# A three-block language tower on one core: the start-up waits and the order of the first loads are rearranged

## The chip, the cores and the metric

The kernel runs on one core of a Trainium2 chip. Time is the device time of one execution in microseconds (us); the profile is one execution of it recorded by the hardware profiler. TensorE is called PE, VectorE DVE, ScalarE ACT, GpSimd POOL and SyncE SP, as in the profile.

## What is computed

64 sequences of 128 tokens go through three blocks, each 192 wide. The first reads an embedding row per token, adds a table of positions, and runs a transformer layer; the second is an energy-style attention; the third sends each token to two of eight experts. Cut to what matters:

```python
x = emb[tokens] + _pos_encoding(L, D, emb.dtype)              # block 1, 64 x 128 tokens, D = 192
q = heads(x @ wq + bq); k = heads(x @ wk + bk); v = heads(x @ wv + bv)      # 12 heads of 16
weights = softmax(einsum('bhqd,bhkd->bhqk', q, k) / sqrt(dh))
attn_out = einsum('bhqk,bhkd->bhqd', weights, v) @ wo + bo
h1 = layer_norm(x + attn_out, gamma1, beta1)
h  = layer_norm(h1 + relu(h1 @ w1 + b1) @ w2 + b2, gamma2, beta2)
h  = h + attention_energy(_layernorm(h), Wq, Wk, betas)        # block 2, 12 heads
h  = h + top2_experts(_layernorm(h), router_w, w1, w2)         # block 3, 8 experts of 512
```

## The kernel before

One tile is one sequence: 128 tokens on the partitions. Tile `t` passes through the stages of blocks 1 and 2 and through the router in a software pipeline: every engine runs `body(i)` for i = 0 to 70, and `at(i, skew, stage)` calls a stage for tile `i - skew`. The order inside each engine's `body` is written out by hand, and the engines meet only through semaphores. After tile 63 comes the expert phase, 136 slots of 128 rows each.

The change touches only what comes ahead of, and in, pass 0.

- `SP` issues the loads. `tok` (the token numbers) comes first, then the nine loads of `CONSTS`, all on the count `consts_in`: `ident` (for transposes by PE), `hmask`, `betas`, `bqk`, `pe` (position table), `counts`, `tri`, `w_qkv` and `rows` (seven row vectors copied to all partitions). Then it waits until POOL has the zero rows ready (`zeros_ready`) and writes them to five spare places in HBM (`regions`, and `out` four times, count `spare_out`). Then come the eight loads of `LATE` (weights of the later stages, count `late_in`), and after `x_ready` the two expert weight tensors `m1` and `m2` (the trace calls both `m_sb<-in_m`, 3072 KB each). Only then does it store results.
- `POOL` gathers the embedding rows of a tile (`gather`, an indirect DMA into `xg`), adds the positions (`embed`, into `x`, count `x_ready`), and adds the positions plus `bo` (`res`, into `h_ring`). There is one `xg`: `gather(t)` waits for `res(t - 1)`. Ahead of pass 0 it issues `gather(0)`, clears several buffers (eight counts on `setup` in all), waits for `consts_in` and for DVE, makes `pebo_sb`, and completes the zero rows.
- `PE` transposes `x` in `xT`. ACT copies that from PSUM in `cxT`. Then PE multiplies by `wqkv_sb` (`qkv`), DVE brings out queries, keys and values, and PE makes the scores (`s`). `xT(t)` for t > 0 waits for ACT's exponentials of tile t - 1 (`p0_ready`).
- `ACT` in front of its first copy waits for `consts_in`, `zeros_ready` and for all five writes of zero rows (`spare_out`). Its first instruction is a table load.
- `DVE` turns token numbers into gather indices, waits for `consts_in`, and makes the masks and running tables (eleven counts on `mask_step`).

The waits that ACT drops have other keepers: SP waits for `spare_out` ahead of the expert phase, ACT for `zeros_ready` there too.

Of the kernel before, what the change touches and what calls it, by code (L numbers as in the profile page):

```python
# [6 lines left out]
ACT = mybir.ActivationFunctionType  # L7
# [6 lines left out]
P = 128  # L14
# [25 lines left out]
U = 4  # L40
# [6 lines left out]
def tower_kernel(nc, tok, emb, pe, ident, hmask, w_qkv, bqk, rows, wo, w1, b1, w2, wa, betas, wqk,  # L47
                 rw, m1, m2, tri, counts, tile_no, out, regions):
    ctx = ExitStack()
    with ctx:  # L50
        def sb(name, shape, dt=F32):
            return ctx.enter_context(nc.sbuf_tensor(name, shape, dt))

        def sem(name):
            return ctx.enter_context(nc.semaphore(name))
# [4 lines left out]
        pe_sb = sb("pe_sb", [P, D])  # L60
        id_sb = sb("id_sb", [P, P])
        mask_sb = sb("mask_sb", [P, RH])
        maska_sb = sb("maska_sb", [P, RH])
        maskb_sb = sb("maskb_sb", [P, 2, RH])
        betas_sb = sb("betas_sb", [P, 2])
        wqkv_sb = sb("wqkv_sb", [P, 4 * P + 2 * D])
        bqk_sb = sb("bqk_sb", [P, 3])
        rows_sb = sb("rows_sb", [P, len(ROWS), D])
# [11 lines left out]
        half_sb = sb("half_sb", [P, 1])  # L80
# [10 lines left out]
        counts_sb = sb("counts_sb", [P, 2 * E + K + SPARE])  # L91
# [28 lines left out]
        hid = sb("hid", [P, FM, P])  # L120
# [40 lines left out]

        imp = sb("imp", [P, E])
        rinv = sb("rinv", [P, E])
        until = [sb(f"until{n}", [P, 2 * E]) for n in range(4)]
# [54 lines left out]


        tok_in = sem("tok_in")
        consts_in = sem("consts_in")
        late_in = sem("late_in")
        moe_in = sem("moe_in")
        setup = sem("setup")
        tok_step = sem("tok_step")
        tok_fixed = sem("tok_fixed")
        mask_step = sem("mask_step")  # L230
        zeros_ready = sem("zeros_ready")
        filled_out = sem("filled_out")
        spare_out = sem("spare_out")
# [133 lines left out]
        def later(n):  # L367

            return not isinstance(n, int) or n > 0
# [10 lines left out]
        def slot_tiles(eng, body):  # L380

            for n in range(U):
                body(0, n)
            with eng.Fori(1, SLOTS // U - 1) as g:
                for n in range(U):
                    body(g, n)
            for n in range(U):
                body(SLOTS // U - 1, n)

        def at(i, skew, stage):  # L390

            if 0 <= i - skew < T:
                stage(i - skew)

        def hrow(t):

            return h_ring[:, t % RING, :]
# [2 lines left out]

        CONSTS = [(id_sb[:], ident), (mask_sb[:], hmask), (betas_sb[:], betas), (bqk_sb[:], bqk), (pe_sb[:], pe),
                  (counts_sb[:], counts), (hid[:, 0, :], tri), (wqkv_sb[:], w_qkv), (rows_sb[:], rows)]
        LATE = [(wo_sb[:], wo), (w1_sb[:], w1), (b1_sb[:], b1), (w2_sb[:], w2), (wa_sb[:], wa),
                (wqk_sb[:], wqk), (rw_sb[:], rw), (tile_no_sb[:], tile_no)]

        @block.sync
        def _(sp):
            sp.dma_start(tok_sb[:], tok).then_inc(tok_in, 16)  # L410
            for dst, src in CONSTS:
                sp.dma_start(dst, src).then_inc(consts_in, 16)

            sp.wait_ge(zeros_ready, 3)
            sp.dma_start(regions[E * R:E * R + SPARE * P, :].rearrange("(s p) w -> p s w", p=P),
                         zero_rows[:]).then_inc(spare_out, 16)
            for n in range(U):
                sp.dma_start(out[TOKENS + 2 * n * P:TOKENS + 2 * (n + 1) * P, :].rearrange("(s p) d -> p s d", p=P),
                             zero_rows[:, 2 * n:2 * n + 2, 0:D]).then_inc(spare_out, 16)
            for dst, src in LATE:  # L420
                sp.dma_start(dst, src).then_inc(late_in, 16)
            sp.wait_ge(x_ready, 1)
            sp.dma_start(m1_sb[:], m1).then_inc(moe_in, 16)
            sp.dma_start(m2_sb[:], m2).then_inc(moe_in, 16)

            def store_h2(t):
                sp.wait_ge(h2_ready, t + 1)
                if t > 0:
                    sp.wait_ge(h2_out, 16 * t)
                sp.dma_start(out[bass.ds(t * P, P), :], hrow(t)).then_inc(h2_out, 16)  # L430

            for t in range(T):
                store_h2(t)

            sp.wait_ge(zeros_ready, 3)
            sp.wait_ge(filled_out, 1)
            for e in range(0, E, 2):
                end = sp.value_load(filled_tab[0:1, e:e + 1], min_val=e * R, max_val=e * R + T * P)
                sp.dma_start(regions[bass.ds(end, P), :], zero_rows[:, e, :]).then_inc(zeros_out, 16)


            sp.wait_ge(spare_out, 16 * (1 + U))
            sp.wait_ge(scattered, 16 * K * T)
            sp.wait_ge(zeros_out, 16 * E)
            sp.wait_ge(table_ready, 2)

            def load_rows(g, n):
                j = U * g + n
                first = sp.value_load(first_tab[0:1, bass.ds(j, 1)], min_val=0, max_val=E * R + (SPARE - 1) * P)
                if later(g):  # L450
                    sp.wait_ge(xe_ps, j - U + 1)
                    sp.wait_ge(dest_ready, j - U + 1)
                sp.dma_start(xr[:, n, :], regions[bass.ds(first, P), :]).then_inc(xr_in[n], 16)

            slot_tiles(sp, load_rows)
            for n in range(2):
                sp.wait_ge(added[n], 16 * (SLOTS // 2))
# [3 lines left out]
        def _(pool):  # L461
# [85 lines left out]
            pool.memset(vpad[:], 0.0).then_inc(setup, 1)  # L547
            pool.memset(pads[:], 0.0).then_inc(setup, 1)
            pool.memset(zero_rows[:], 0.0).then_inc(setup, 1)
            pool.wait_ge(setup, 8)  # L550
            pool.wait_ge(consts_in, 16 * len(CONSTS))
            pool.wait_ge(mask_step, 3)
# [5 lines left out]
            def body(i):  # L558
                if i > 0:
                    at(i, 0, gather)  # L560
                at(i, 4, eps2)
                at(i, 5, norq2)
                at(i, 4, pow2)
                at(i, 6, ids)
                at(i, 0, embed)
                at(i, 0, res)
                at(i, 3, h1b)
                at(i, 3, pow1)
                at(i, 4, spr20)
                at(i, 2, pow0)  # L570
                at(i, 1, norm2)
                at(i, 7, sc1)
                at(i, 7, sc0)
                at(i, 5, eps3)
                at(i, 5, pow3)

            pool.wait_ge(zeros_ready, 3)
            tiles(body)

            def add_results(g, n):  # L580
# [21 lines left out]

        @block.tensor
        def _(pe_):
            pe_.wait_ge(consts_in, 16 * len(CONSTS))
            pe_.wait_ge(setup, 8)

            pe_.wait_ge(mask_step, 11)
            def transposed_pair(dst, src):
                pe_.transpose(dst[:, 0:P], src[:, 0:P], id_sb[:])  # L610
                return pe_.transpose(dst[:, P:2 * P], src[:, DT:D], id_sb[:])
# [186 lines left out]
            def rank(t):  # L798
# [2 lines left out]
                pe_.matmul(RANK, tri_bf[:], chosen_sum[:], start=True, stop=True)  # L801
                pe_.matmul(COUNT, ones_bf[:], chosen_sum[:], start=True, stop=True).then_inc(rank_ps, 1)

            def body(i):
                if i == 1:
                    pe_.wait_ge(late_in, 16 * len(LATE))
                at(i, 5, a)
                at(i, 0, xT)
                at(i, 6, rank)
                at(i, 4, s2)  # L810
                at(i, 1, pT1)
                at(i, 1, pT0)
                at(i, 5, u)
                at(i, 1, pT2)
                at(i, 2, h1T)
                at(i, 0, qkv)
                at(i, 4, tok)
                at(i, 1, o)
                at(i, 2, ff1)
                at(i, 0, s)  # L820
                at(i, 1, yy)
                at(i, 4, p2T2)
                at(i, 5, x2nT)
                at(i, 4, p2T1)
                at(i, 3, xnT)
                at(i, 2, ff2)
                at(i, 4, p2T0)
                at(i, 5, lg)
                at(i, 3, qk2)

            tiles(body)


# [63 lines left out]

        @block.scalar
        def _(act):
            act.wait_ge(consts_in, 16 * len(CONSTS))  # L900
            act.wait_ge(zeros_ready, 3)
            act.wait_ge(spare_out, 16 * (1 + U))

            def copy(dst, src):
                return act.activation(dst, src, ACT.Copy)  # L905
# [156 lines left out]
        def _(dve):  # L1062
# [6 lines left out]
            dve.tensor_scalar(idx_sb[:], tok_sb[:], 0.0, float(V - 1), ALU.max, ALU.min).then_inc(tok_fixed, 1)  # L1069
            dve.wait_ge(consts_in, 16 * len(CONSTS))  # L1070
            dve.wait_ge(setup, 8)
# [526 lines left out]
```

## Time and profile before

| | us |
|---|---|
| median of 3 runs | 1861.0 |
| lowest, highest | 1860.18, 1864.68 |
| profiled execution, its own time | 1863.8 |
| profiled execution, span | 1862.0 |
| PE busy | 1759.5 |
| DVE, ACT, POOL busy | 1356.6, 1111.0, 978.1 |

The span runs from the first to the last recorded instruction; the device time also holds 1.8 us around it. Busy time says how much work an engine has, not whether others wait for it. For this the views of waits, of the chain that ended last and of the single instructions in order of time are read.

### The profile page before, as it was taken

How to read it: one execution, taken by the hardware profiler on the slowest of the kernel's cores; microseconds unless marked ns; L12 is line 12 of the kernel's file. 1: busy time of each engine (PE TensorE's matmuls, PEld its weight loads, DVE VectorE, ACT ScalarE, POOL GpSimd, SP SyncE). 2: the span in 40 equal slices, each digit the busy share in tenths (PEclk: the TensorE clock that was granted, in tenths of full speed). 3: DMA queues.
4: the chain of work that ended last, by engine and by line, in shares of the span. 5: the costliest groups of instructions: out<-in, count | busy, mean ns of one | idle time of the engine just before them, and what ended most of it. 6: DMA issues, size and time to landing. Idle time of an engine off the chain costs nothing.

```text
span 1862.0 us, 51545 instructions
## 1 busy us (share of the span) xinstructions
PE 1759.5 (94%) x17042; PEld 1501.7 (81%) x17042; DVE 1356.6 (73%) x4649; ACT 1111.0 (60%) x4626; POOL 978.1 (53%) x1313
## 2 busy tenths in 40 slices
PE   3899999999999999999999999999758999999997
PEld 2688888888888888888888888888657888888886
DVE  1588888888888888888888888887655555555564
ACT  1578778778778778777777777777512222222221
POOL 2345555555555555555554554554325555555555
PEclk9899999999999999999999999999879999999999
DMA  7000000000000000000000000000023334333333
GB/s 250 8 11 19 26 21 19 25 21 19 26 21 20 26 21 20 26 21 19 25 21 19 26 22 19 26 21 15 25 58 56 57 57 59 56 58 59 56 58 43
DMA packets 63808, 67.79 MB, mean 36 GB/s; under 512 B 9857, under 2 KB 59522, under 8 KB 63362
## 3 DMA queue, kind: packets, MB, share of 16 engines
q0 software_dynamic: 28800, 32.85, 10.8%
q1 hardware_dynamic: 34242, 32.05, 5.7%
q8 instruction: 112, 1.84, 0.4%
q14 instruction: 78, 0.64, 0.1%
q10 hardware_dynamic: 576, 0.41, 0.1%
HBM read 30.02 MB, written 35.27 MB: 35 GB/s over the span
## 4 chain that ended last, share of the span: by engine, by line
PE 69%; DMA 14%; POOL 5%; issue 4%; POOLq 4%; DVE 2%; ACT 1%; SPq 1%; DVEq 0%; ACTq 0%
DMA out<-prob,dest 13%; PE ps L660 10%; PE ps L645 10%; PE ps L721 7%; PE ps L706 5%; PE ps L686 3%; PE ps L785 3%; POOLq L584 3%; PE ps L710 3%; PE ps L771 3%; PE ps L776 2%; POOL out L595 2%; POOL ptick_sb L593 2%; PE ps L610 2%; PE ps L692 2%
## 5 line engine op out<-in xcount | busy, mean ns | idle before, releaser
L914 ACT ACTIVATE prob<-ps,nmax 128x128 f32<-128x128 f32 x1536 | 546.0, 406 | 19.8 <-DVE nmax L1109 19.8
L914 ACT ACTIVATION_READ_ACCUMULATOR prob<-ps,nmax 128x1 f32 x1536 | 379.1, 247 | 0.0
L1043 ACT ACTIVATE prob<-ps 128x512 f32<-128x512 f32 x136 | 81.3, 598 | 358.9 <-PE ps L862 358.9
L1109 DVE TENSOR_REDUCE nmax<-ps 128x8 f32<-128x1024 f32 (+1 forms) x256 | 242.4, 947 | 51.7 <-PE ps L645 51.6
L595 POOL DMA_INDIRECT out<-prob,dest x136 | 217.6, 1600 | 49.1 <-issue 46.4
L660 PE MATMUL ps<-id_sb,prob 128*128 128x128 f32 x1536 | 233.1, 283 | 9.5 <-DVE prob L1120 4.1
L660 PEld LDWEIGHTS ps<-id_sb,prob 128*128 128x128 f32 x1536 | 179.9, 144 | 49.6 <-issue 39.2
L496 POOL TENSOR_TENSOR sd<-mv,half_sb 128x1 f32<-128x1 f32 x64 | 35.3, 552 | 346.3 <-DVE mv L1175 346.3
L858 PE MATMUL ps<-prob,w_now 128*128 128x128 f32 x1088 | 152.6, 284 | 23.2 <-DVE w_now L1436 21.4
L858 PEld LDWEIGHTS ps<-prob,w_now 128*128 128x128 f32 x1088 | 136.5, 193 | 43.5 <-DVE w_now L1436 37.5
L1120 DVE TENSOR_TENSOR prob<-prob,rsum 128x1024 f32<-128x1024 f32 x128 | 158.9, 1242 | 4.2
L905 ACT ACTIVATE probT<-ps 128x512 f32<-128x512 f32 x192 | 110.6, 609 | 84.7 <-PE ps L660 84.7
L593 POOL TENSOR_TENSOR ptick_sb<-half_sb 128x1 f32<-128x1 f32 x136 | 46.1, 339 | 185.9 <-DMA out<-prob,dest 116.8
L721 PE MATMUL ps<-w_sb,hid 128*128 128x192 f32 x768 | 139.8, 332 | 0.0
L721 PEld LDWEIGHTS ps<-w_sb,hid 128*128 128x128 f32 x768 | 123.1, 190 | 7.1 <-issue 0.2
L905 ACT ACTIVATE prob2T<-ps 128x512 f32<-128x512 f32 x192 | 116.9, 609 | 15.6 <-PE ps L660 15.5
L955 ACT ACTIVATE hid<-ps,b_sb 128x128 f32<-128x128 f32 x192 | 56.7, 367 | 95.0 <-PE ps L712 95.0
L483 POOL TENSOR_TENSOR prob<-prob,rsum 128x512 f32<-128x512 f32 x64 | 66.6, 1041 | 84.3 <-DVE rsum L1133 84.3
L474 POOL TENSOR_TENSOR x<-xg,pe_sb 128x192 f32<-128x192 f32 x64 | 83.5, 1304 | 39.8 <-DMA xg<-in_emb,idx_sb 39.7
L706 PE MATMUL ps<-h1T_sb,w_sb 128*128 128x128 f32 x768 | 102.6, 283 | 0.0
L706 PEld LDWEIGHTS ps<-h1T_sb,w_sb 128*128 128x128 f32 x768 | 90.5, 191 | 12.5 <-issue 12.5
L862 PE MATMUL ps<-prob,w_now 64*128 64x128 f32 x1088 | 98.3, 300 | 0.0
(234 smaller groups left out, 4908.6 us busy)
## 6 DMA issues: line engine op xcount, KB each, us to landing
probT<-regions SPq DMA_DIRECT2D x136, 100.5 KB, 1.9
m_sb<-in_m SPq DMA_DIRECT2D x2, 3072.0 KB, 15.8
out<-h_ring SPq DMA_DIRECT2D x64, 96.0 KB, 1.6
out<-prob,dest POOLq DMA_INDIRECT x136
regions<-xs,slot POOLq DMA_INDIRECT x128
w_sb<-in_w SPq DMA_DIRECT2D x2, 576.0 KB
xg<-in_emb,idx_sb POOLq DMA_INDIRECT x64, 3.4
regions<-zero_rows SPq DMA_DIRECT2D x1, 804.0 KB, 5.0
```

Source lines behind the costliest of these rows:

```text
L474: pool.tensor_tensor(x[:], xg[:], pe_sb[:], ALU.add).then_inc(x_ready, 1)
L595: pool.indirect_dma_start(out, bass.IndirectOffsetOnAxis(ap=dest[n][:, 0:1], axis=0), yo[:, n % 2, :], None, compute_op=ALU.add).then_inc( ...
L645: mm = pe_.matmul(dst[:, o:o + RH * P], (q if m < 4 else mix)[rows, :], (k_lo if m < 4 else k_hi)[rows, :, :].rearrange("p h n -> p (h n)" ...
L660: mm = pe_.transpose(dst[:, n * P:(n + 1) * P], src[:, 4 * part + n, :], id_sb[:])
L706: pe_.matmul((FA if m < h else FB)[:, m % h * P:(m % h + 1) * P], w1_sb[:, m * P:(m + 1) * P], lo if m < h else hi, start=(m % h == 0), st ...
L721: mm = pe_.matmul(ZZ, hid[:, m, :], w2_sb[:, m, :], start=(m == 0), stop=(m == FM - 1))
L858: pe_.matmul(ps[:, 2 * s + m % 2, m // 2 * P:(m // 2 + 1) * P], w1_now[:, s, m * P:(m + 1) * P], xeT[:, s, m % 2 * P:(m % 2 + 1) * P], sta ...
L862: mm = pe_.matmul(ps[:, 2 * s + m % 2, m // 2 * P:(m // 2 + 1) * P], w1_now[r:r + DT, s, EI + m // 2 * P:EI + (m // 2 + 1) * P], xeT[r:r + ...
L905: return act.activation(dst, src, ACT.Copy)
L914: e = act.activation(dst[:, h, :], src[:, h * P:(h + 1) * P], ACT.Exp, bias=nm[:, h:h + 1], accum_out=ls[:, h:h + 1])
L1109: return dve.tensor_reduce(dst[:, h0:h1], src[:, h0 * P:h1 * P].rearrange("p (h n) -> p h n", n=P), AX.X, ALU.max, negate=True)
L1120: return dve.tensor_tensor(buf[:, h0:h1, :], buf[:, h0:h1, :], rs[:, h0:h1, None].broadcast_to([P, h1 - h0, P]), ALU.mult)
```

## The change

`pe` and `ident` leave `CONSTS` for a list `FIRST` with a count of its own, `first_in`, and are issued right behind `tok`. `w_qkv` is now first in `CONSTS`. `LATE` is issued ahead of SP's wait for the zero rows. POOL's `embed(0)` and PE's `xT(0)` stand ahead of the waits for `consts_in`, `setup` and `mask_step` and wait for `first_in` instead. ACT waits only for one `setup` count, runs an exponential on one column (`warm_sb`, whose result nothing reads), and has no other wait ahead of `cxT(0)`.

```diff
-        CONSTS = [(id_sb[:], ident), (mask_sb[:], hmask), (betas_sb[:], betas), (bqk_sb[:], bqk), (pe_sb[:], pe),
-                  (counts_sb[:], counts), (hid[:, 0, :], tri), (wqkv_sb[:], w_qkv), (rows_sb[:], rows)]
+        FIRST = [(pe_sb[:], pe), (id_sb[:], ident)]
+        CONSTS = [(wqkv_sb[:], w_qkv), (bqk_sb[:], bqk), (mask_sb[:], hmask), (betas_sb[:], betas),
+                  (counts_sb[:], counts), (hid[:, 0, :], tri), (rows_sb[:], rows)]
...
             sp.dma_start(tok_sb[:], tok).then_inc(tok_in, 16)
+            for dst, src in FIRST:
+                sp.dma_start(dst, src).then_inc(first_in, 16)
             for dst, src in CONSTS:
                 sp.dma_start(dst, src).then_inc(consts_in, 16)
+            for dst, src in LATE:
+                sp.dma_start(dst, src).then_inc(late_in, 16)
 
             sp.wait_ge(zeros_ready, 3)
...
-            for dst, src in LATE:
-                sp.dma_start(dst, src).then_inc(late_in, 16)
             sp.wait_ge(x_ready, 1)
...
             pool.memset(zero_rows[:], 0.0).then_inc(setup, 1)
+            pool.wait_ge(first_in, 16 * len(FIRST))
+            embed(0)
             pool.wait_ge(setup, 8)
             pool.wait_ge(consts_in, 16 * len(CONSTS))
...
-                at(i, 0, embed)
+                if i > 0:
+                    at(i, 0, embed)
...
-            pe_.wait_ge(consts_in, 16 * len(CONSTS))
-            pe_.wait_ge(setup, 8)
-
-            pe_.wait_ge(mask_step, 11)
+            pe_.wait_ge(first_in, 16 * len(FIRST))
...
+            xT(0)
+            pe_.wait_ge(consts_in, 16 * len(CONSTS))
+            pe_.wait_ge(setup, 8)
+            pe_.wait_ge(mask_step, 11)
+
...
-                at(i, 0, xT)
+                if i > 0:
+                    at(i, 0, xT)
...
-            act.wait_ge(consts_in, 16 * len(CONSTS))
-            act.wait_ge(zeros_ready, 3)
-            act.wait_ge(spare_out, 16 * (1 + U))
+            act.wait_ge(setup, 1)
+            act.activation(warm_sb[:], half_sb[:], ACT.Exp)
```

The changed source is ten lines longer, so that line 610 of before is line 615 of the changed kernel, 905 is 915, and 474 is 479.

SP's queue from the last constant to the first expert tensor, before (`w_sb` stands for `w1_sb` and `w2_sb`, `m_sb` for `m1_sb`; in brackets the semaphores waited for):

```order
L412 DMA rows_sb<-in_rows 128x1344
L415 DMA regions<-zero_rows 128x8x201 [waits zeros_ready]
L418 DMA out<-zero_rows 128x2x192 x4
L421 DMA wo_sb<-in_wo 128x384
L421 DMA w_sb<-in_w 128x1152
L421 DMA b_sb<-in_b 128x6
L421 DMA w_sb<-in_w 128x1152
L421 DMA wa_sb<-in_wa 128x640
L421 DMA wqk_sb<-in_wqk 128x576
L421 DMA rw_sb<-in_rw 128x16
L421 DMA tile_no_sb<-in_tile_no 1x136
L423 DMA m_sb<-in_m 128x6144 [waits x_ready]
```

The same place in the changed kernel:

```order
L417 DMA rows_sb<-in_rows 128x1344
L419 DMA wo_sb<-in_wo 128x384
L419 DMA w_sb<-in_w 128x1152
L419 DMA b_sb<-in_b 128x6
L419 DMA w_sb<-in_w 128x1152
L419 DMA wa_sb<-in_wa 128x640
L419 DMA wqk_sb<-in_wqk 128x576
L419 DMA rw_sb<-in_rw 128x16
L419 DMA tile_no_sb<-in_tile_no 1x136
L422 DMA regions<-zero_rows 128x8x201 [waits zeros_ready]
L425 DMA out<-zero_rows 128x2x192 x4
L428 DMA m_sb<-in_m 128x6144 [waits x_ready]
```

The eight late loads have moved ahead of the wait and of the five writes.

POOL ahead of its second gather, before:

```order
L549 MEMSET zero_rows 128x1608
L553 COPY xs<-counts_sb 128x2 [waits mask_step,consts_in,setup]
L554 ISA
L554 TENSOR_TENSOR pebo_sb<-pe_sb,rows_sb 128x192
L555 COPY zero_rows<-counts_sb 128x8
L556 MEMSET zero_rows 128x8x8
L474 TENSOR_TENSOR x<-xg,pe_sb 128x192 [waits rows_in,zeros_ready]
L479 TENSOR_TENSOR h_ring<-xg,pebo_sb 128x192
L467 DMA xg<-in_emb,idx_sb 128x192 [waits res_ready]
```

And in the changed kernel:

```order
L554 MEMSET zero_rows 128x1608
L479 ISA
L479 TENSOR_TENSOR x<-xg,pe_sb 128x192 [waits rows_in,first_in]
L560 COPY xs<-counts_sb 128x2 [waits mask_step,consts_in,setup]
L561 TENSOR_TENSOR pebo_sb<-pe_sb,rows_sb 128x192
L562 COPY zero_rows<-counts_sb 128x8
L563 MEMSET zero_rows 128x8x8
L484 TENSOR_TENSOR h_ring<-xg,pebo_sb 128x192 [waits zeros_ready]
L472 DMA xg<-in_emb,idx_sb 128x192 [waits res_ready]
```

The addition of `embed(0)` now comes ahead of the wait for the constants; the number of instructions is the same.

## Rows read from the trace of the kernel before

**Rows 1.** The page's part 1: busy time, share and instructions of each engine.

```profile
PE 1759.5 (94%) x17042; PEld 1501.7 (81%) x17042; DVE 1356.6 (73%) x4649; ACT 1111.0 (60%) x4626; POOL 978.1 (53%) x1313
```

**Rows 2.** The chain that ended last, 0 to 60 us: start, length, what.

```profile
4.53 0.43 SPq L412
5.00 6.25 DMA rows_sb<-in_rows
...
12.98 0.41 SPq L415
...
16.55 5.32 DMA out<-zero_rows
22.02 1.28 ACT L905
23.31 0.39 ACT xT_sb L905
23.75 0.79 PE ps L626 x2
```

**Rows 3.** The timeline, 0 to 75 us: start, length, instruction, idle before it and releaser.

```profile
4.20 1.15 POOL L467 DMA_INDIRECT xg<-in_emb,idx_sb  x1 [3.34 <-DVE idx_sb L1069]
...
6.38 1.47 POOL L549 MEMSET zero_rows<- 128x1608 f32 x1
...
12.09 0.07 DVE L1081 MEMSET imp<- 128x8 f32 x1
...
13.03 0.59 POOL L474 TENSOR_TENSOR x<-xg,pe_sb 128x192 f32<-128x192 f32 x1
...
13.77 0.45 PE L610 MATMUL ps<-id_sb,x 128*128 128x128 f32 x1 [13.77 <-POOL x L474]
...
14.01 0.42 PE L611 MATMUL ps<-id_sb,x 128*128 128x128 f32 x1
14.45 1.03 POOL L467 DMA_INDIRECT xg<-in_emb,idx_sb  x1 [0.28 <-POOL h_ring L479]
...
20.94 0.58 POOL L474 TENSOR_TENSOR x<-xg,pe_sb 128x192 f32<-128x192 f32 x1 [5.45 <-DMA xg<-in_emb,idx_sb]
```

**Rows 4.** SP's queue in the same timeline.

```profile
17.15 0.57 SPq L421 DMA_DIRECT2D wo_sb<-in_wo  x1
...
21.91 0.35 SPq L423 DMA_DIRECT2D m_sb<-in_m  x1
```

**Rows 5.** Gathers issued in 0:8, 13:20 and 60:1400: median us to landing.

```profile
xg<-in_emb,idx_sb POOLq DMA_INDIRECT x1, 5.8
...
xg<-in_emb,idx_sb POOLq DMA_INDIRECT x1, 6.4
...
xg<-in_emb,idx_sb POOLq DMA_INDIRECT x60, 3.4
```

**Rows 6.** SP's loads: wqkv_sb issued in 4.1:6, then both m_sb, KB and landing.

```profile
wqkv_sb<-in_w_qkv SPq DMA_DIRECT2D x1, 448.0 KB, 3.7
...
DMA to landing us min/median/max: 12.3/15.8/19.2
```

**Rows 7.** Windows, SP alone: window, length, granted clock, DMA share, GB/s.

```profile
3.00:4.00 1.00, 1.00 0.16 3
...
9.00:10.00 1.00, 1.00 0.74 304
```

**Rows 8.** PE later: timeline at 36 us, chain at 29 and 45 us.

```profile
36.15 0.45 PE L610 MATMUL ps<-id_sb,x 128*128 128x128 f32 x1 [4.35 <-ACT prob L914]
...
29.31 2.50 PE ps L645 x12
...
45.54 1.46 PE ps L645 x11
```

**Rows 9.** Windows: PE, PEld, DVE, ACT, POOL busy, clock, DMA; then PE alone.

```profile
52.00:56.00 4.00, 3.26 (x15) 3.03 (x16) 2.13 (x5) 2.06 (x7) 2.04 (x2) 0.50 0.05 9
...
100.00:500.00 400.00, 400.00 (x4222) 1.00 0.08 21
```

More of the change, by code:

```diff
@@ L160, in tower_kernel @@
         rt = [sb(f"rt{i}", [P, 1]) for i in range(4)]
+        warm_sb = sb("warm_sb", [P, 1])
         imp = sb("imp", [P, E])
@@ L223, in tower_kernel @@
         tok_in = sem("tok_in")
+        first_in = sem("first_in")
         consts_in = sem("consts_in")
```

## The prediction

> **What bounds the kernel now.** The page's first part comes first: PE is busy for 1759.5 us of the span of 1862.0 [rows 1]. From 100 to 500 us it has no gap at all, 400.00 busy of 400.00 [rows 9]. So the tiles and experts are a block of fixed length that ends as much earlier as it starts earlier. What is left to look at is the start.
>
> The chain of waits shows what the start waits for [rows 2]. Look at how little in it is arithmetic: the load of `rows` is issued at 5.00 and lands 6.25 later; DVE's small tables follow; POOL makes `pebo_sb` and completes the zero rows; SP issues the zero rows from 12.98; the last of these writes takes 5.32 from its issue at 16.55; at 22.02 ACT begins with a table load of 1.28; its copy of the transposed tile starts at 23.31; and PE begins the projections at 23.75. From there on the chain is tile 0 itself: scores, maxima, exponentials, then the second tile.
>
> The timeline shows who was ready before ACT was [rows 3]. `x` was made at 13.03 to 13.62 and PE's two transposes ran from 13.77 to 14.43. So ACT's copy had its data 7.6 us before it began: 22.02 - 14.43. Two stages of delay lie one behind the other. The transposes wait for POOL's work on zeros and `pebo_sb`, and the copy waits for writes that it does not read.
>
> **The change, part by part.** I follow each input of the first projection.
>
> Tile 0's transposed copy. `gather(0)` is issued at 4.20 and lands 5.8 later, at 10.0 [rows 3, 5]. The three gathers' rows give the span for this one: 3.4 when the DMA engines are nearly free, 5.8 and 6.4 beside bulk transfers. I take 5.8, since `rows` is still behind it in the same seconds; 3.4 and 6.4 are kept as bounds. `pe` and `ident` are now SP's second and third DMA, small, and in long before. POOL's memsets end at 6.38 + 1.47 = 7.85, so POOL is waiting too. `embed(0)` takes 0.59, to 10.6. From its end to the start of the transposes it was 13.77 - 13.62 = 0.15, from there to their end 0.66: 11.4. ACT finds its table loaded, since the load and the new exponential (one column, issued at about 1 us) have only an idle engine before them. A hop of about 0.1 and then 0.44 from the start of the copy to the projections (23.75 - 23.31) bring PE to 11.95. With a gather of 6.4 it is 12.55.
>
> The constants. `rows` is SP's tenth DMA before and after, so it is issued at 5.00 again. If it lands at 11.25 again, DVE's last table is through at 12.16 [rows 3] and PE may begin at about 12.3. It may land earlier: `w_qkv` (448 KB, issued at 4.53 [rows 2], 3.7 us to land [rows 6]) now stands five places further ahead, 0.47 us each, and goes out at about 2.2, into seconds in which the engines moved next to nothing, 3 GB/s at 3 to 4 us [rows 7]. `rows` is 688 KB, which at 304 GB/s [rows 7] is 2.3 us; behind an early `w_qkv` it could be in at about 9.2, and PE free at about 10.2.
>
> The projections begin at the later of the two: 11.95 to 12.55 by the gather, 10.2 to 12.3 by the constants. I take 12.3, the middle of what the gather allows and the upper end of the constants. **The term is 23.75 - 12.3 = 11.4 us.** The bounds with nothing else changed: a gather of 3.4 gives `x` at 8.5 and leaves the constants to decide at 10.2, a gain of 13.5; a gather of 6.4 gives 11.2.
>
> The table load of 1.28 us lies inside this term, not beside it: ACT stood before a copy whose data had long been there. The Trainium skill, page "ScalarE: Activation LUTs", section "What ACT_TABLE_LOAD costs", gives 1.28 us for the load and 1.38 for a drain, 2.66 in all. By it alone the earlier load would be worth 1.38 more than the row says, and the gain 12.8. The trace has the copy at 23.31, 0.01 behind the load's end, so no such drain is in the path and nothing is added.
>
> What is moved on SP. The eight late issues took from 17.15 to 21.91, so 4.8 us [rows 4]. They now run from about 5.45 to 10.2, while SP waits for POOL's zero rows anyway (12.98 before [rows 2]); cost nothing. Without that cover, if the zero rows were ready at once, the writes would be up to 4.8 later, and nobody waits for them before the expert phase. The zero rows keep their time, because POOL then still waits for DVE's tables; `m1` and `m2` go out at 17.15 in place of 21.91. They are wanted only in the expert phase.
>
> What is late next. `late_in` is waited for by PE and ACT in pass 1. PE's transpose of tile 1 stood at 36.15 [rows 8] and now comes at 24.7; the late weights are 2.0 MB issued by 10.2, with 7 us of room even at 304 GB/s. `gather(1)` comes behind `res(0)` on POOL: `embed(0)` is already gone there, so it is issued at about 13.9 in place of 14.45 and at 6.4 us lands at 20.3; `x` of tile 1 is made by 20.9. It was made at 21.5, and had 14.6 us of room; now it has 3.8. `norm2(0)` and `pow0` stand behind it on POOL, wanted only after tile 0's exponentials. This is the tightest new place, and it costs nothing unless the gather takes over 10.2 us.
>
> PE's clock. The granted clock reads 1.00 in the early windows [rows 7], but the score products of tile 0 take 2.50 us and those of tile 1 1.46 [rows 8], so the start ran at the lower of the two levels, 1.2 GHz, and the higher came between these two. At 52 to 56 us it was granted 0.50 again [rows 9]. If this pattern moves with the work, nothing changes. If it falls otherwise, the score row prices one batch at 1.0 us and a pass of tile work at about 2. I take 0, with plus or minus 2 in the range.
>
> The sum: the profiled execution's own time, 1863.8 - 11.4 = 1852.4. That execution is 2.8 above the median of the three runs. For the median, 1861.0 - 11.4 = 1849.6, and I predict 1850.
>
> **The rivals.**
>
> *The first gather becomes the last input* (gain of 7 to 9.5). Before, only constants were moving while `gather(0)` was; now 2.0 MB of late weights are on the same engines from about 6 us. Its 5.8 end about when the constants' data do, which speaks for a gather that gets through only when the bulk is through. Constants, tokens, gather and late weights together are 3.5 MB, 11.6 us at 304 GB/s; a gather that waited for all would land at about 14.3, with PE at 16.3: gain 7.5, 1853.5. Against: `gather(1)` landed at 20.85, ahead of the last zero write at 21.87, with the late loads already issued behind it. A middle is likelier, two us more, 1852.
> The Trainium skill, page "DMA: Bandwidth & Descriptors", section "Queues, rings and completion order", has each DMA engine take turns between the queues packet by packet, but a completion count lands only after every earlier write of that engine, from any queue. The first half speaks for a gather hardly hurt, the second for this rival.
>
> *`rows` itself is held up by the late loads behind it.* If loads in flight share evenly, `rows` ends with them at about 14, PE begins at 15.2 and the gain is 8.6. The two expert tensors speak against it: issued 0.4 us apart, one lands after 12.3 and the other after 19.2 [rows 6], so they were served one after the other.
>
> *The gain is given back at tile 1.* Zero rows and then `m1` and `m2` follow `gather(1)` 4.8 us sooner. Every us of that gather beyond 10.2 is lost one for one. At 14 us the gain is 7.6; at 17 it is 4.6, within what can be told.
>
> *Slower than before.* The same place carried further: if `gather(1)` gets through only when the 6.3 MB of `m1` and `m2` are in, which before was at about 41.5 (22.3 + 19.2), now near 36.8, the transpose of tile 1 would come at 37.5 in place of 36.15, 1.4 later: 1862.4. It decides from a landing after 35.4, and a loss of over 0.3% needs 41. Against it: before, the gather landed in 6.4 while the last of the bulk behind it landed at 41.5.
>
> *The change does not shorten anything because the tiles catch up anyway.* For this some later stage would have to wait for a fixed time; from 100 us on PE has no such gap [rows 9].
>
> **How the numbers follow.** Forecast as worked out (gain 10.5 to 12.5) 0.60; early landings (up to 13.5) 0.07; one of the first two rivals (7 to 10.5) 0.20; given back at tile 1 or by the clock, gain under 5.6, 0.09; slower 0.04. About 0.3%, 5.6 us, is what a measurement of this kernel can tell from no change. With a quarter of the last case within 0.3%, that makes faster 0.87, same 0.10, slower 0.03. The range runs from the early landings with some of the clock's 2 us, 1846, to the middle of the late gather with the clock against it, 1855.
>
> **What the profile would show.** ACT's table load near 1 us and a copy at 11.5; the transposes right behind `embed(0)`; the first projection at 12.3 in place of 23.75; the transpose of tile 1 near 24.7, released by ACT's exponentials and not by `x`; and the same distances as before from there on. The first step is wrong if `gather(0)` lands after 10.7, the second if the projections wait for `mask_step` beyond 12.3, and the last if tile 1's transpose is released by POOL. Any of these late by over six us, or a different PE clock over several passes, would make the prediction wrong.

## The result and the profile after

The changed kernel takes 1851.31 us (median of 6 runs, 1848.3 to 1851.8), the kernel before beside it 1861.71 (6 runs). The ratio is 0.994, 95% interval 0.9927 to 0.9953: faster by 0.6%, more than the 0.3% that can be told. The medians differ by 10.4 us; the ratio stands for 11.2, with 8.7 to 13.6 inside its interval. The spans of the two profiled executions differ by 12.0 (1862.0 and 1850.0).

Part 1 of the page, to be held against [rows 1]. PE's busy time is the same to 1 us, so what went was waiting:

```profile
span 1850.0 us, 51545 instructions
PE 1758.6 (95%) x17042; PEld 1501.4 (81%) x17042; DVE 1355.4 (73%) x4649; ACT 1111.2 (60%) x4627; POOL 979.5 (53%) x1313
```

The chain that ended last, from 0 to 60 us (start, length, what), as in [rows 2]:

```profile
5.00 6.47 DMA rows_sb<-in_rows
11.67 0.26 DVE maskb_sb L1084 x2
12.63 0.76 PE ps L631 x2
...
18.17 2.50 PE ps L650 x12
...
33.85 1.46 PE ps L650 x11
```

The zero rows, their writes, the table load and ACT's copy have left it. The load of `rows` is still there, and PE's projections follow DVE's last table (12.31 + 0.07) by 0.25. The timeline (start, length, instruction; in brackets the idle time before it and what ended it) has the same instructions as [rows 3]:

```profile
0.76 1.28 ACT L912 ACT_TABLE_LOAD   x1 [0.76 <-PEq L1598]
...
2.05 0.20 ACT L912 ACTIVATE warm_sb<-half_sb 128x1 f32<-128x1 f32 x1
...
4.24 1.15 POOL L472 DMA_INDIRECT xg<-in_emb,idx_sb  x1 [3.38 <-DVE idx_sb L1079]
...
10.35 0.59 POOL L479 TENSOR_TENSOR x<-xg,pe_sb 128x192 f32<-128x192 f32 x1 [2.47 <-DMA xg<-in_emb,idx_sb]
...
11.08 0.44 PE L615 MATMUL ps<-id_sb,x 128*128 128x128 f32 x1 [11.08 <-POOL x L479]
...
11.78 0.38 ACT L915 ACTIVATE xT_sb<-ps 128x256 f32<-128x256 f32 x1 [9.52 <-PE ps L616]
...
12.31 0.07 DVE L1091 MEMSET imp<- 128x8 f32 x1
...
12.63 0.76 PE L631 MATMUL ps<-xT_sb,wqkv_sb 128*128 128x128 f32 x2 [0.90 <-DVE imp L1091]
...
14.03 1.03 POOL L472 DMA_INDIRECT xg<-in_emb,idx_sb  x1 [0.28 <-POOL h_ring L484]
...
20.89 0.58 POOL L479 TENSOR_TENSOR x<-xg,pe_sb 128x192 f32<-128x192 f32 x1 [5.83 <-DMA xg<-in_emb,idx_sb]
...
25.01 0.45 PE L615 MATMUL ps<-id_sb,x 128*128 128x128 f32 x1 [4.35 <-ACT prob L924]
```

The projections start at 12.63 in place of 23.75, 11.12 sooner. Tile 1's transpose stands at 25.01 in place of 36.15, 11.14 sooner, and ACT releases it, not POOL: its `x` was made at 21.47, so the room there is 3.5 us. Later transposes of `x` on PE show how the lead grows. Of the changed kernel, tile 5:

```profile
93.02 0.33 PE L615 MATMUL ps<-id_sb,x 128*128 128x128 f32 x1
```

and of before:

```profile
105.18 0.33 PE L610 MATMUL ps<-id_sb,x 128*128 128x128 f32 x1
```

The lead is now 12.16, and stays near it to the end of the span (12.0). About 1 us came between tile 1 and tile 5. Half of it, from 11.15 to 11.69, came within tile 1's projections, from PE's clock. One product of tile 1's projections in the changed kernel, and the same of before, 11.3 us apart:

```profile
31.21 0.37 PE L636 MATMUL ps<-xT_sb,wqkv_sb 64*128 64x128 f32 x1
```

```profile
42.49 0.58 PE L631 MATMUL ps<-xT_sb,wqkv_sb 64*128 64x128 f32 x1
```

In the changed kernel it ran at the higher level already, before at the lower.

The loads beside it, in the windows 0:8 and 20:36 (issues, KB, median us to landing):

```profile
rows_sb<-in_rows SPq DMA_DIRECT2D x1, 672.0 KB, 6.5
wqkv_sb<-in_w_qkv SPq DMA_DIRECT2D x1, 448.0 KB, 3.3
xg<-in_emb,idx_sb POOLq DMA_INDIRECT x1, 6.0
...
xg<-in_emb,idx_sb POOLq DMA_INDIRECT x1, 8.3
```

`rows` landed at 11.47, not earlier than the 11.25 of before. The third gather met the expert weights and took 8.3 us, and nothing waited for it: its `x` was made at 36.7, tile 2's transpose came at 39.64.

### The profile page after: what moved, and what is told of

Same layout as the page of the kernel before. It is cut to its first block, busy times and chain, and to the rows that moved or that the text cites. A ratio compares the mean times of both kernels' runs of the same rounds, so it can differ in the third digit from the quotient of the medians.

```text
span 1850.0 us, 51545 instructions
## 1 busy us (share of the span) xinstructions
PE 1758.6 (95%) x17042; PEld 1501.4 (81%) x17042; DVE 1355.4 (73%) x4649; ACT 1111.2 (60%) x4627; POOL 979.5 (53%) x1313
## 4 chain that ended last, share of the span: by engine, by line
PE 70%; DMA 14%; POOL 5%; issue 4%; POOLq 4%; DVE 2%; ACT 1%; SPq 0%; DVEq 0%
DMA out<-prob,dest 13%; PE ps L665 10%; PE ps L650 10%; PE ps L726 7%; PE ps L711 5%; PE ps L691 3%; PE ps L790 3%; POOLq L592 3%; PE ps L715 3%; PE ps L776 3%; PE ps L781 2%; POOL out L603 2%; POOL ptick_sb L601 2%; PE ps L615 2%; PE ps L697 2%
```

## The experiments

Eight kernels in two groups, each group on one chip with runs of the kernel before among them. Times of an experiment are its median in us; the last two columns are of its profiled execution.

| | time | before, same chip | ratio (95%) | projections start | tile 1's transpose |
|---|---|---|---|---|---|
| before | | | | 23.75 | 36.15 |
| changed kernel | 1851.31 | 1861.71 | 0.9940 (0.9927 to 0.9953) | 12.63 | 25.01 |
| ACT's waits dropped, alone | 1852.98 | 1863.05 | 0.9948 (0.9931 to 0.9964) | 14.81 | 27.67 |
| the same with the exponential | 1853.80 | 1863.05 | 0.9954 (0.9938 to 0.9971) | 14.76 | 26.93 |
| first count alone | 1862.97 | 1863.05 | 0.9997 (0.9986 to 1.0008) | 23.75 | 36.12 |
| changed, late weights behind | 1852.23 | 1863.05 | 0.9951 (0.9933 to 0.9969) | 11.94 | 27.94 |
| changed, no exponential | 1852.29 | 1863.25 | 0.9940 (0.9925 to 0.9955) | 13.24 | 25.62 |
| changed, expert weights ahead | 1852.59 | 1863.25 | 0.9941 (0.9928 to 0.9955) | 13.21 | 25.58 |
| changed, `rows` on its own count | 1851.81 | 1863.25 | 0.9941 (0.9927 to 0.9954) | 12.84 | 24.17 |
| the same, `rows` and late weights held back | 1849.46 | 1863.25 | 0.9926 (0.9913 to 0.9940) | 9.79 | 22.16 |

### ACT's waits dropped, alone

```diff
         def _(act):
-            act.wait_ge(consts_in, 16 * len(CONSTS))
-            act.wait_ge(zeros_ready, 3)
-            act.wait_ge(spare_out, 16 * (1 + U))
```

> The kernel before, with ACT's three waits in front of its first copy dropped and nothing else. Theory (two delays in series, the waits for the zero rows behind the one for the constants): ACT's table load now stands right behind PE's transposes at 14.4, the copy at 15.8 and the projections at 16.2, 7.5 us sooner than 23.75; time 7 to 8 us below before, unless tile 1 gives some back: its transpose would come at 28.6, and the late weights, still issued from 17 to 22, have to be in by then (they should land near 27). Rival (the drop of ACT's waits is worth little, since the late weights then hold pass 1): the gain is under 5 us.

The timeline of this kernel:

```profile
0.76 1.28 ACT L901 ACT_TABLE_LOAD   x1 [0.76 <-PEq L1584]
...
14.37 0.38 ACT L901 ACTIVATE xT_sb<-ps 128x256 f32<-128x256 f32 x1 [12.33 <-PE ps L611]
...
14.81 0.79 PE L626 MATMUL ps<-xT_sb,wqkv_sb 128*128 128x128 f32 x2 [0.47 <-ACT xT_sb L901]
...
27.67 0.47 PE L610 MATMUL ps<-id_sb,x 128*128 128x128 f32 x1 [4.80 <-DMA tile_no_sb<-in_tile_no]
```

These three deleted lines give 8.94 us at the projections out of the 11.12 of the whole change, and the median is 10.1 below that of before. The expectation of 16.2 was wrong by the table load: I had it wait for the transposes, but it stands at 0.76. It had been late before only because the waits stood ahead of it. The last row shows what was next: PE waits for the last of the late weights, about 0.5 us beyond the point, 12.4 behind the projections, at which it would have gone on (27.2). The transpose reads none of these weights; the wait for them stands ahead of everything in PE's pass 1.

### The same with the exponential

```diff
+            act.wait_ge(setup, 1)
+            act.activation(warm_sb[:], half_sb[:], ACT.Exp)
```

> The kernel before with ACT's waits dropped and the one-column exponential put in their place, so that the table is loaded early. Theory: copy at 14.5, projections at 14.95, 8.8 us sooner than before and 1.25 sooner than without the exponential; transpose of tile 1 wanted at 27.3, about when the late weights land, so up to 1 us may be lost there. If the Trainium skill's drain of 1.38 us (page ScalarE: Activation LUTs, section What ACT_TABLE_LOAD costs) were in the path, the step from no exponential to exponential would be 2.6 us, not 1.3.

The projections start at 14.76 against 14.81. The exponential gains nothing, neither the 1.3 us nor the 2.6: there was no load left in the path to take out, so this pair says nothing on a drain. The two times overlap run by run.

### The first count alone

The changed kernel with ACT's three waits and the place of the late weights put back as before.

> The changed kernel with ACT's waits and the late weights put back as before: position table and identity on their own count, the first embed and transposes ahead of the waits. Theory: the transposes come at about 11 in place of 13.8, but ACT's copy still waits for the zero rows at 22, so the projections stay at 23.7 and the time is that of before, within 1 us. Rival (this part by itself saves its 2.7 us): 1859.

Its timeline:

```profile
10.61 0.45 PE L614 MATMUL ps<-id_sb,x 128*128 128x128 f32 x1 [10.61 <-POOL x L478]
...
21.93 1.28 ACT L915 ACT_TABLE_LOAD   x1 [21.93 <-DMA out<-zero_rows]
...
23.75 0.77 PE L630 MATMUL ps<-xT_sb,wqkv_sb 128*128 128x128 f32 x2 [12.48 <-ACT xT_sb L915]
```

The transposes come 3.2 us sooner and the projections do not move by 0.01. The ratio is 0.9997 (0.9986 to 1.0008). The delays are in series, and taking the first away is worth nothing while the second stands. With the second gone, the first count and the new places of the loads together bring the projections 14.76 - 12.63 = 2.1 us forward.

### Late weights behind the spare rows

```diff
-            for dst, src in LATE:
-                sp.dma_start(dst, src).then_inc(late_in, 16)
-
             sp.wait_ge(zeros_ready, 3)
...
+            for dst, src in LATE:
+                sp.dma_start(dst, src).then_inc(late_in, 16)
             sp.wait_ge(x_ready, 1)
```

> The changed kernel with the late weights issued behind the spare rows again. Theory: projections still at 12.4 (perhaps 0.2 sooner, as nothing follows the constants), but the transpose of tile 1, at 25.0 in the changed kernel, now waits for late weights issued from 17 to 22, which land near 26.5 to 28: 1.5 to 3 us lost, 1853 to 1854.5. Rival (the move of the late weights is worth nothing, they would be in anyway): the same time as the changed kernel, 1851.

Its timeline:

```profile
11.94 0.77 PE L630 MATMUL ps<-xT_sb,wqkv_sb 128*128 128x128 f32 x2 [0.86 <-DVE imp L1090]
...
27.94 0.47 PE L614 MATMUL ps<-id_sb,x 128*128 128x128 f32 x1 [7.97 <-DMA tile_no_sb<-in_tile_no]
...
40.71 0.45 PE L614 MATMUL ps<-id_sb,x 128*128 128x128 f32 x1 [3.31 <-ACT prob L923]
```

At tile 1 the theory holds: PE is 2.9 us behind the changed kernel. It idles 7.97 for the late weights, but 4.35 of that is what the changed kernel idles there for ACT, so the late weights add 3.6. At tile 2 it is only 1.1 behind (40.71 and 39.64), and 0.9 us of what it caught up is a wait that it is spared: while PE stood still, DVE, ACT and POOL finished tile 0's probabilities, so PE ran on into transposes for which the changed kernel waits. The other 0.9 is PE's clock. Tile 1's projections, whose first two products take 0.76 at 29.16 in the changed kernel, ran at the higher level here:

```profile
31.11 0.46 PE L630 MATMUL ps<-xT_sb,wqkv_sb 128*128 128x128 f32 x2
```

At tile 5 it stands at 92.42, even ahead of the changed kernel's 93.02. PE's windows from 60 to 80 us (window, length, busy, granted clock, DMA share, GB/s), here and then in the changed kernel:

```profile
60.00:80.00 20.00, 17.88 (x159) 1.00 0.05 11
```

```profile
60.00:80.00 20.00, 18.92 (x150) 0.87 0.05 11
```

So the time, 1852.23, can't be told from the changed kernel's, and the loss of 1.5 to 3 us that I expected is not shown. The move takes 3.6 us of waiting away at tile 1; that it makes the whole faster was not shown. The move has a price too: with nothing behind the constants the first gather took 5.4 us and `rows` 5.8, in place of 6.0 and 6.5, and the projections start at 11.94 in place of 12.63.

### No exponential in the changed kernel

```diff
-            act.wait_ge(setup, 1)
-            act.activation(warm_sb[:], half_sb[:], ACT.Exp)
```

> The changed kernel without the one-column exponential and its wait. After the two runs from the kernel before, in which the table load stood at 0.76 us with and without the exponential: the load is at 0.76 again, the projections start at 12.6, and the time is that of the changed kernel within 1 us (1850 to 1852.5). Rival (the exponential takes the load off the path): load at 11.8, projections at 13.5.

The table load is at 0.76 again, and the time is within 1 us. The projections came at 13.24 and not 12.6, because the constants landed at 12.1 here: `rows` took 7.1 us and the gather 6.5. All three kernels of this group that issue `rows` at 5.00 have 6.5 for the gather, and none has the 6.0 of the changed kernel. So the start is uncertain by about 0.6 us from one execution or chip to another.

### Expert weights ahead of the zero rows

```diff
             for dst, src in LATE:
                 sp.dma_start(dst, src).then_inc(late_in, 16)
+            sp.dma_start(m1_sb[:], m1).then_inc(moe_in, 16)
+            sp.dma_start(m2_sb[:], m2).then_inc(moe_in, 16)
 
             sp.wait_ge(zeros_ready, 3)
...
-            sp.wait_ge(x_ready, 1)
-            sp.dma_start(m1_sb[:], m1).then_inc(moe_in, 16)
-            sp.dma_start(m2_sb[:], m2).then_inc(moe_in, 16)
```

> The changed kernel with the two expert weight tensors (6.3 MB) issued right behind the late weights, ahead of the zero rows. This is the prediction's slower rival carried further: all of the bulk now stands ahead of the second gather. If a gather gets through only when the bulk issued ahead of it is in: near 26, x of tile 1 at 27, its transpose released by POOL and 2 us late, about 1853.5. If a gather takes turns with the bulk: landing 7 to 9 us after its issue at 14, x at 22 to 23.5, transpose still released by ACT at 25.0, and the time of the changed kernel, 1851.

Its timeline, and the landing of the two expert tensors (min, median, max):

```profile
10.55 0.35 SPq L420 DMA_DIRECT2D m_sb<-in_m  x1
...
14.60 1.03 POOL L471 DMA_INDIRECT xg<-in_emb,idx_sb  x1 [0.28 <-POOL h_ring L483]
...
22.94 0.58 POOL L478 TENSOR_TENSOR x<-xg,pe_sb 128x192 f32<-128x192 f32 x1 [7.31 <-DMA xg<-in_emb,idx_sb]
...
25.58 0.44 PE L614 MATMUL ps<-id_sb,x 128*128 128x128 f32 x1 [4.34 <-ACT prob L923]
```

```profile
DMA to landing us min/median/max: 14.8/18.3/21.8
```

The first expert tensor was issued at 10.55 and landed 14.8 later, at 25.4; the second at 32.7. The gather was issued behind both and landed at 22.9, ahead of either. The gather did not wait for the bulk in front of it; it was slowed, to 8.3 us. Tile 1's transpose is still released by ACT. That refutes the rival that ended slower.

### `rows` on a count of its own, then held back

```diff
-                  (counts_sb[:], counts), (hid[:, 0, :], tri), (rows_sb[:], rows)]
+                  (counts_sb[:], counts), (hid[:, 0, :], tri)]
...
+            sp.dma_start(rows_sb[:], rows).then_inc(vecs_in, 16)
             for dst, src in LATE:
...
+            pool.wait_ge(vecs_in, 16)
             pool.tensor_tensor(pebo_sb[:], pe_sb[:], row["bo"], ALU.add).then_inc(zeros_ready, 1)
...
                 if t > 0:
                     dve.wait_ge(o_ps, t)
+                else:
+                    dve.wait_ge(vecs_in, 16)
```

> The changed kernel with the row vectors on a count of their own, waited for only where they are read (POOL's pebo_sb, DVE's first values); nothing is issued at another time. Theory (the constants and the first gather now limit the projections almost together): DVE's tables come at about 8.5 to 9.5, and the projections follow ACT's copy at 11.8, so start at 12.2, 0.4 us sooner: 1850.9, not told from the changed kernel. Rival (the wait for the row vectors is the one limit left): projections at 10, 2.5 us gained.

DVE's last table is through at 8.89 in place of 12.38, and the projections are released by ACT's copy, at 12.84. With the gather's 6.5 us in place of 6.0 that is 0.4 sooner than the two kernels before it in the table. So without the row vectors the limit is the gather. Tile 1's transpose, at 24.17, is 11.3 behind the projections here and 12.4 in the changed kernel. That 1.0 us is PE's clock in this execution: tile 0's scores ran at the higher level already. The same six products in the changed kernel, and then in this one:

```profile
18.17 1.23 PE L650 MATMUL ps<-kbd_lo,qT 32*128 32x256 f32 x6 [1.91 <-DVE vpad L1115]
```

```profile
18.38 0.71 PE L653 MATMUL ps<-kbd_lo,qT 32*128 32x256 f32 x6 [1.91 <-DVE vpad L1120]
```

The second kernel adds one line ahead of `rows` and the late weights:

```diff
+            sp.wait_ge(rows_in, 16)
             sp.dma_start(rows_sb[:], rows).then_inc(vecs_in, 16)
```

> As the run before, and SP issues the row vectors and the late weights only when the first gather has landed. Theory (the gather took 6.0 us because of the bulk beside it): it lands in 3.4 to 4, at 7.6 to 8.2; x at 8.5 to 8.8, copy at 9.5 to 9.8, projections at 9.9 to 10.3, so 2.3 to 2.7 us sooner; the late weights, 2.7 us later, are still in by 20. Tile 1's transpose at 22.5 and 1848.5. Rival (the gather is slow by itself at the start): it lands at 10 again, everything behind it is later, and the projections start at 12.4 or later, the row vectors landing near 14 to 15 and holding up the values.

Its timeline, and the landings of the issues in 0:8:

```profile
4.15 1.15 POOL L475 DMA_INDIRECT xg<-in_emb,idx_sb  x1 [3.29 <-DVE idx_sb L1083]
...
7.69 0.33 SPq L420 DMA_DIRECT2D rows_sb<-in_rows  x1
7.82 0.60 POOL L482 TENSOR_TENSOR x<-xg,pe_sb 128x192 f32<-128x192 f32 x1
...
9.26 0.38 ACT L919 ACTIVATE xT_sb<-ps 128x256 f32<-128x256 f32 x1 [7.00 <-PE ps L620]
...
9.79 0.76 PE L635 MATMUL ps<-xT_sb,wqkv_sb 128*128 128x128 f32 x2 [0.56 <-ACT xT_sb L919]
...
22.16 0.44 PE L619 MATMUL ps<-id_sb,x 128*128 128x128 f32 x1 [4.34 <-ACT prob L928]
```

```profile
rows_sb<-in_rows SPq DMA_DIRECT2D x1, 672.0 KB, 3.9
wqkv_sb<-in_w_qkv SPq DMA_DIRECT2D x1, 448.0 KB, 3.3
xg<-in_emb,idx_sb POOLq DMA_INDIRECT x1, 3.5
```

The gather took 3.5 us in place of 6.5, and `rows`, issued 2.7 us later, took 3.9 in place of 7.0: it landed at 11.6 against 12.0. So the loads behind the gather had been slowing it. `rows` in its turn no longer met the gather or the last of the constants; which of them had cost it the 3 us is not shown. The projections start 2.8 us sooner than in the changed kernel. The median of 1849.46 is 13.8 below before and 2.35 below the kernel without the line, and its slowest run (1850.07) is below all but one of the 14 runs of the other three kernels of its group. Its ratio, 0.9926, has an interval that overlaps the changed kernel's. POOL's clearing of the zero rows, which ends just ahead of 7.82, now limits as much as the gather does.

## Why the prediction was right

- **The path** was as forecast, its last step late by 0.3 us. The projections start at 12.63 (12.3 forecast), released by DVE's last table and not by ACT's copy, which was through at 12.16. By the prediction's own sign, a wait for `mask_step` beyond 12.3, its second step missed. Tile 1's transpose stands at 25.01 (24.7), released by ACT. The term, 11.4 us, measured 11.12 at the projections; the 12.0 over the span holds about 1 us from PE's clock that was not in the sum. The time, 1851.3, is 1.3 above the forecast of 1850, and inside the range of 1846 to 1855.
- **The first gather** took 6.0 us for 5.8. The late gather, one of the rivals, was real as a mechanism but small: without the late weights behind it, it takes 5.4 and 5.5 (the kernel with the late weights behind, and that with the first count alone). Most of its delay comes from `rows`, since with `rows` and the late weights held back it takes 3.5.
- **The constants.** The step that missed is "it may land earlier", with `rows` in at 9.2. It landed at 11.47. I divided its bytes by a rate of 304 GB/s, but the engines did not run at it. (The text does not show either how the 2.3 us, which from 5.00 end at 7.3, come to 9.2.) SP's windows of the changed kernel (window, length, granted clock, DMA share, GB/s) show them half used from 5 to 7 us, with the gather in flight:

```profile
5.00:6.00 1.00, 1.00 0.58 106
6.00:7.00 1.00, 1.00 0.57 66
7.00:8.00 1.00, 1.00 0.90 177
```

  In the last kernel, where `rows` is not issued before 7.69, the windows from 5 to 7 us read much the same, 82 and 102 GB/s. So little of `rows` can have moved before 7 us. An early `w_qkv` was done sooner (3.3 us from 2.15), but that brought `rows` nothing. The forecast took the upper end of this bound, so the sum was hardly hurt.
- **The exponential and the table load.** That nothing is added for a load whose data path was idle was right; that the load goes early on account of the exponential was wrong. It goes early on account of the waits that were deleted. The Trainium skill's drain ("ScalarE: Activation LUTs", section "What ACT_TABLE_LOAD costs") did not show where the load was in the path: ACT's copy began 0.01 us behind the load's end both before (23.31) and with the first count alone (23.22).
- **Late weights** were costed at nothing, with the cover of SP's wait named. SP's issues ran from 5.47 to 10.25, as forecast. The cost was elsewhere. `rows` took 6.5 to 7.1 us in the four kernels that issue them right behind it, and 5.8 and 6.0 in the two of the same order that do not. So the rival on `rows` was real, but worth about 1 us and not 3. The text also left out the gain: in their old place they would have held tile 1's transpose to 27.94, 3.6 us of added wait, of which the later tiles make up most.
- **`gather(1)` with the bulk behind it**: 20.9 was forecast for the `x` of tile 1, 21.47 measured, 3.5 us of room for 3.8. Even with the bulk ahead of it the room was enough.
- **PE's clock** was taken at 0, plus or minus 2. It gave about 1 us more between tile 1 and tile 5. That it can fall otherwise, at the 1.0 us of one batch of scores, is seen in the kernel with `rows` on its own count.

## What to carry to other kernels

At the start of a kernel read for each engine's first instruction which wait ended last and whether the instruction reads that data. Three waits for data that the instruction behind them did not read were worth four fifths of this change at the projections, and the separate first count was worth nothing while they stood. Large loads that are wanted later should not share the seconds of the small indirect gather on which the first tile hangs: holding 2.7 MB back for 2.7 us brought the gather 3 us sooner and the row vectors no later. A late wait at one tile is not yet lost time: of 2.9 us at tile 1 nothing was left at tile 5, in part by PE's clock.

## What the runs showed of the hardware

- A gather of 96 KB took 3.5 us nearly alone, 5.4 to 5.8 beside the 672 KB of `rows`, 6.0 to 6.5 with the late weights behind `rows` too, and 6.6 to 8.8 beside the 3072 KB tensors, and it landed ahead of a bulk load that was issued 4 us before it. This agrees with the Trainium skill, "DMA: Bandwidth & Descriptors", section "Queues, rings and completion order", where each DMA engine takes turns between queues.
- The two expert tensors of one queue, issued 0.4 us apart, landed in the order of issue, after 14.8 and 21.8.
- ScalarE's table load of 1.28 us stood at 0.76 us with or without an early activation, once no wait stood ahead of it.
- SP's issue of one load took 0.43 us in the first 5 us. Later it took anything from 0.33 to 1.77, and not by the size of the load: 1.25 for 8 KB in the last kernel, 0.35 for 3072 KB in the kernel before. What sets it is not shown. The longest, with the late weights behind the spare rows:

```profile
17.17 1.77 SPq L425 DMA_DIRECT2D w_sb<-in_w  x1
```
